# Attention phase of a vision tower: thin matmuls set between dense ones, two buffers for the transposed input, three unread matmuls per batch

## The chip, the cores and the metric

One core of one Trainium2 chip runs the whole program. The metric is the device time of one execution in microseconds. Less than 0.5% (10 us) is about what a measurement of this kernel cannot tell from no change.

## The reference

A token stage makes x0 (32 batches of 128 tokens by 1024) from state-space kernels. A class row is set in front of each batch, and then come an attention layer, a mixture of low-rank experts, a second attention by similarity, and a quantized feed-forward layer. Only the first attention layer matters here:

```
h = h + attn(layernorm(h))                       # h: 32 x 129 x 1024
qk = x @ Wqk.T + b ; v = x @ Wv.T + b            # 8 heads of 16
attn = softmax(q @ k.T) / sqrt(128)              # per head, 129 keys
out = (attn @ v) @ Wo.T + Wo_b
```

## The kernel before

The program has a token phase (to about 222 us of the profile), the attention phase `attend_phase` (to about 718 us), and a last phase for the rest. Only the attention phase is changed.

It treats one batch of 128 tokens at a time, as a software pipeline written by hand. Each engine has a list of stages with an offset; the helper `pipeline` walks through steps i, and in step i each stage (name, offset) is called for batch i + offset, in the order of the list. The engine's instructions are issued in just that order, so a stage that waits for a semaphore holds up all that stands behind it on its engine. Steps begin at -3 and are unrolled by two, so buffers are chosen by k, the parity of the batch. Batches count from 0 to 31.

The stages that matter, with their lines:

- SyncE (the SP queue) issues all transfers: `store_pair`(-5) L753, `load`(3) L728 brings x0 for the first normalization into one of two buffers, `turn_h`(1) L740 and `turn_l`(1) L745 transpose the two 16-bit halves of the normalized input into `xTh` and `xTl`, `store`(-3) L749 writes the residual sum x1, `reload`(0) L734 brings x0 once more for the residual sum, then `quant_out` L724 in even steps and `quant_in` L718 in odd ones, for the quantizer of later weights that runs alongside. `load` waits until batch b - 2 was normalized; `reload(b)` waits for x1 of batch b - 2, that is for `residual` in the same step; `turn_h(b)` waits for the V projection of batch b - 1, since there is one buffer xT.
- TensorE (PE): `project_q`(0) and `project_kv`(0) make q, k, v of one batch with 24 matmuls of 128 columns each (L774, L779; helper `column`); `turn_o`(-2) L845 transposes the attention output; `turn_p`(-1) L802 transposes the probabilities; `out_project`(-2) is L854 to L857, for each half of 512 columns three dense matmuls and one for the bias with 3 rows; `score0`, `score1` L810 are the scores; `mean_x`(-4) L838, L839 are 16 matmuls with one column; `values`(-1) L827 multiplies probabilities and values, 8 matmuls with 17 columns. `project_q` waits for `mean_out`, `turn_o(b)` for the residual of batch b - 1, `values(b)` for `kv` of batch b + 1, which `keep` gives.
- ScalarE (ACT): `keys`(0) L914 takes q and k out of the accumulator, `exps`(-1) L922 and L924, `o_out`(-2) L909, `p_out`(-1) L894, `norm_x`(2), `norm_1`(-3), `high`(2), `high_1`(-4), `integers`(0) L930.
- VectorE (DVE): `stats_1`(-3) and `norm_a`(3) are sums for the two normalizations (lines of a helper, L680 to L686: by the tile `at_st` and the order of the list it can be seen which is which); `o_low`(-2) L1111, `low_1`(-4) L1107; `keep`(0) L1098 and L1101 takes v and the class column out of the accumulator; `quantum`(0) L1072 to L1080 is the quantizer, long in even steps; `residual`(-2) L1089; `mean_out`(-4) L1153; `softmax`(0) L1135 to L1144 finds the row maxima; `norm_o`(-1) L1121 to L1130; `x_low`(2) L1116.
- GpSimd raises the variances to the power -1/2.

The orders of the lists before:

```
SP:  store_pair, load, turn_h, turn_l, store, reload, ffn_in, bias_rows, quant_out, quant_in
PE:  project_q, turn_o, project_kv, turn_p, out_project, score0, mean_x, score1, values
ACT: high_1, exps, o_out, keys, norm_x, p_out, norm_1, high, integers, sizes
DVE: stats_1, o_low, low_1, keep, norm_a, prepare, quantum, residual, mean_out, softmax, norm_o, x_low
```

In the first eight steps SP also brings the expert weights in (`ffn_in`), between `reload` and the quantizer's transfers.

Of the kernel before, what the change touches and what calls it, by code (L numbers as in the profile page):

```python
# [23 lines left out]
F16 = mybir.dt.float16  # L24
# [4 lines left out]
P = 128  # L29
B, T, N, D = 32, 128, 64, 1024  # L30
KT = D // P
HEADS, HD = 8, 16
# [48 lines left out]
def capped(count):  # L81

    return min(count, B) if isinstance(count, int) else count
# [6 lines left out]
def pipeline(eng, stages, head, tail, total=B, unroll=2):  # L90

    offsets = [offset for _, offset in stages]

    def step(turn, k, static):
        for stage, offset in stages:
            if not static or 0 <= unroll * turn + k + offset < total:
                stage(unroll * turn + k + offset, turn + (k + offset) // unroll, (k + offset) % unroll)

    for i in range(-max(offsets), head):
        step(i // unroll, i % unroll, True)
    with eng.Fori(head // unroll, tail // unroll) as turn:
        for k in range(unroll):
            step(turn, k, False)
    for i in range(tail, total - min(offsets)):
        step(i // unroll, i % unroll, True)
# [484 lines left out]
def attend_phase(nc, w, ident, carried, dram):  # L592

    with ExitStack() as ctx:
# [26 lines left out]
        ones = sb("ones", [P, 1])  # L621
        xl = sb("xl", [P, D])
        xT = sb("xT", [P, KT, P])
        pair16 = xT[:].rearrange("p a b -> p (a b)").bitcast(F16).rearrange("p (k a b) -> p k a b", k=2, a=KT)
        eo, kus, kb = sb("eo", [P, 2]), sb("kus", [P, 2]), sb("kb", [P, 2])
        bo3, ones3 = sb("bo3", [3, D], BF16), sb("ones3", [3, P], BF16)
        wpair = sb("wpair", [P, 2, 2, KT, P], F16)
# [9 lines left out]
        y = ps("y", [P, D])  # L637

        with ExitStack() as sub:
# [13 lines left out]
            prologue = {"qc": scores[:, 0, 0:1], "kc": scores[:, 1, 0:1], "vc": scores[:, 4, :],  # L653
                        "crow": small[:, 0:2 * P + 2 * HEADS], "U": y[:, 0:KT * 2 * HEADS]}
            xh, xlow = xp[:, 0:D], xp[:, D:2 * D]
            xTh, xTl = pair16[:, 0], pair16[:, 1]
            free = w["wqkv"][:].rearrange("p j t k -> p (j t k)")
            PK = HEADS * KEYS
            p = [free[:, i * PK:(i + 1) * PK].rearrange("p (h k) -> p h k", h=HEADS) for i in range(2)]
# [28 lines left out]
            with nc.Block() as block:  # L688
                @block.sync
                def _(sp):  # L690
# [45 lines left out]
                    def turn_h(b, turn, k):  # L736
                        sp.wait_ge(s["ones16"], 1)
                        sp.wait_ge(s["xh"], b + 1)
                        sp.wait_ge(s["qkv"], b + 1)
                        sp.dma_start_transpose(xTh, xh).then_inc(s["xTh"], 16)  # L740

                    def turn_l(b, turn, k):
                        sp.wait_ge(s["ones16"], 1)
                        sp.wait_ge(s["xlow"], b + 1)
                        sp.dma_start_transpose(xTl, xlow).then_inc(s["xTl"], 16)  # L745

                    def store(b, turn, k):
                        sp.wait_ge(s["x1"], b + 1)
# [16 lines left out]

                @block.tensor
                def _(pe):
                    def column(b, j):
                        out = qkv[:, j, :] if j < 2 else vnew
                        for kt in range(KT):  # L770
                            for part in range(2):
                                l, r = ((wpair[:, part, j, kt, :], xTh[:, kt, :]) if j < 2 else
                                        (xTh[:, kt, :], wvp[:, part, kt, :]))
                                pe.matmul(out, l, r, start=(kt == 0 and part == 0), stop=False)  # L774
                        if j == 0:
                            pe.wait_ge(s["xTl"], 16 * (b + 1))
                        for kt in range(KT):
                            l, r = ((wpair[:, 0, j, kt, :], xTl[:, kt, :]) if j < 2 else (xTl[:, kt, :], wvp[:, 0, kt, :]))
                            last = pe.matmul(out, l, r, start=False, stop=(kt == KT - 1))  # L779
                        return last  # L780

                    def project_q(b, turn, k):
                        pe.wait_ge(s["xTh"], 16 * (b + 1))
                        if isinstance(b, int) and b == 0:
                            pe.wait_ge(s["wlow"], 1)
                        after(pe, s["qk"], b)
                        after(pe, s["mean"], b - 4)
                        column(b, 0)

                    def project_kv(b, turn, k):  # L790
                        column(b, 1)
                        after(pe, s["kv"], b)
                        after(pe, s["o2"], b - 1)
                        if isinstance(b, int) and b == 0:
                            pe.wait_ge(s["wlow"], 2)
                        column(b, 2).then_inc(s["qkv"], 1)

                    def turn_p(b, turn, k):
                        pe.wait_ge(s["p"], b + 1)
# [20 lines left out]
                        pe.wait_ge(s["s0"], b + 1)  # L820
                        pairs(b, 1)

                    def values(b, turn, k):
                        pe.wait_ge(s["pT"], b + 1)
                        pe.wait_ge(s["kv"], capped(b + 2))
                        for h in range(HEADS):
                            last = pe.matmul(small[:, h * (HD + 1):(h + 1) * (HD + 1)], pT[:, h, :],  # L827
                                             vall[:, bass.ds(b, 1), :, h].rearrange("p a e -> p (a e)"),
                                             start=True, stop=True)
                        last.then_inc(s["pv"], 1)  # L830

                    def mean_x(b, turn, k):
                        pe.wait_ge(s["xl1l"], b + 1)
# [10 lines left out]
                        after(pe, s["x1"], b)  # L844
                        pe.transpose(y[:, 0:P], ao[:], ident[:]).then_inc(s["aot"], 1)  # L845

                    def out_project(b, turn, k):
                        pe.wait_ge(s["aoTl"], b + 1)
                        if isinstance(b, int) and b == 0:
                            pe.wait_ge(s["wlow"], 3)  # L850
                            pe.wait_ge(s["bo3"], 48)
                        for half in range(2):
                            cols = slice(half * 512, half * 512 + 512)
                            pe.matmul(y[:, cols], aoTh[:], wop[:, 0, cols], start=True, stop=False)  # L854
                            pe.matmul(y[:, cols], aoTh[:], wop[:, 1, cols], start=False, stop=False)
                            pe.matmul(y[:, cols], aoTl[:], wop[:, 0, cols], start=False, stop=False)
                            last = pe.matmul(y[:, cols], ones3[:], bo3[:, cols], start=False, stop=True)  # L857
                        last.then_inc(s["y"], 1)
                    cT = w["class_xT"]
                    for j, name in enumerate(("wq", "wk")):  # L860
                        for kt in range(KT):
# [9 lines left out]
                    for c, flat in enumerate((w["flat_q"], w["flat_k"])):  # L871
                        for kt in range(KT):
                            last = pe.matmul(prologue["U"].rearrange("p (t c h) -> p t c h", t=KT, c=2)[:, kt, c, :],
                                             flat[:, kt * P:(kt + 1) * P], both[:, c, :], start=True, stop=True)
                    last.then_inc(s["U"], 1)
                    pipeline(pe, [(project_q, 0), (turn_o, -2), (project_kv, 0), (turn_p, -1), (out_project, -2), (score0, 0),
                                  (mean_x, -4), (score1, 0), (values, -1)], 8, 28)

                @block.scalar
                def _(act):  # L880
# [28 lines left out]
                        act.activation(aoTh[:], y[:, 0:P], ACT.Copy).then_inc(s["aoTh"], 1)  # L909

                    def keys(b, turn, k):
                        act.wait_ge(s["qkv"], b + 2)
                        after(act, s["s1"], b)
                        act.activation(qT[:], qkv[:, 0, :], ACT.Identity, bias=bqk[:, 0:1], scale=unscale[:])  # L914
                        for parity in range(2):
                            last = act.activation(kEO[:, parity, :], qkv[:, 1, :], ACT.Identity, bias=kb[:, parity:parity + 1],
                                                  scale=kus[:, parity:parity + 1])
                        last.then_inc(s["qk"], 1)
# [13 lines left out]
                    def sizes(b, turn, k):  # L932

                        if isinstance(b, int) and b >= B - KT:
                            if b == B - KT:
                                act.wait_ge(s["ffn"], 16 * (KT + KT + RT))
                            for t in range(2 * (b - B + KT), 2 * (b - B + KT) + 2):
# [3 lines left out]
                    act.activation(wvp[:, 0, :, 0:P], w["wqkv"][:, 2], ACT.Copy, scale=wscale[:, 0:1]).then_inc(s["whi"], 1)  # L941
                    act.activation(wop[:, 0], w["wo"], ACT.Copy, scale=wscale[:, 0:1]).then_inc(s["whi"], 1)
                    act.wait_ge(s["consts"], 1)
                    pipeline(act, [(high_1, -4), (exps, -1), (o_out, -2), (keys, 0), (norm_x, 2), (p_out, -1), (norm_1, -3),
                                   (high, 2), (integers, 0), (sizes, -5)], 8, 28)

                @block.gpsimd
# [37 lines left out]
                @block.vector  # L985
                def _(dve):
                    dve.memset(ones16[:], 1.0).then_inc(s["ones16"], 1)
                    dve.memset(tick[:], 0.0).then_inc(s["qkv"], 1)
                    go = Chain(dve, s["dve"])
                    ts, tt, stt = dve.tensor_scalar, dve.tensor_tensor, dve.scalar_tensor_tensor  # L990

# [102 lines left out]
                        stats(dve, "l1", b, x1[k], st1, mv1, ve1)  # L1094

                    def keep(b, turn, k):
                        dve.wait_ge(s["qkv"], b + 2)
                        dve.scalar_tensor_tensor(cs[:, :, bass.ds(b, 1), :].rearrange("p c a h -> p c (a h)"),  # L1098
                                                 vnew[:, P:].rearrange("p (c h) -> p c h", c=2), uun[:], cb[:],
                                                 ALU.mult, ALU.add).then_inc(s["cs"], 1)  # L1100
                        dve.scalar_tensor_tensor(vall[:, bass.ds(b, 1), 0:HD, :].rearrange("p a e h -> p h (a e)"),  # L1101
                                                 vnew[:, 0:P].rearrange("p (h e) -> p h e", h=HEADS), usv[:], bvs[:],
                                                 ALU.mult, ALU.add).then_inc(s["kv"], 1)
# [47 lines left out]
                    def mean_out(b, turn, k):  # L1151
                        dve.wait_ge(s["meant"], b + 1)
                        dve.tensor_scalar(mean[:, :, bass.ds(b, 1)], means.unsqueeze(2), 1.0 / X_SCALE, None, ALU.mult)\  # L1153
                           .then_inc(s["mean"], 1)
                    pipeline(dve, [(stats_1, -3), (o_low, -2), (low_1, -4), (keep, 0), (norm_a, 3), (prepare, 3), (quantum, 0),
                                   (residual, -2), (mean_out, -4), (softmax, 0), (norm_o, -1), (x_low, 2)], 8, 28)


        with ExitStack() as sub:
# [982 lines left out]
```

## Time and profile before

| | |
|---|---|
| median of 3 runs | 1918.04 us (1918.02 to 1925.49) |
| profiled execution, its own time | 1921.32 us |
| its span, first to last instruction | 1919.6 us |
| granted TensorE clock, mean of the span | 0.898 |
| busy: PE, DVE, ACT, POOL | 1700.9, 1451.4, 813.3, 165.2 us |
| attention phase, 222 to 718 us | 496.0 us, PE busy 435.95 us, clock 0.79 |

Busy times are sums of instructions. A granted clock of 1.00 is 2.4 GHz and 0.50 is 1.2 GHz; a value between is a mean over a stretch that had both. In a time line a row gives start, duration, engine, line, operation, output and inputs; a bracket at its end says how long the engine had stood idle before it and what released it. SPq is the queue of SyncE; the durations there are those of the issuing, not of the transfer.

### The profile page before, as it was taken

How to read it: one execution, taken by the hardware profiler on the slowest of the kernel's cores; microseconds unless marked ns; L12 is line 12 of the kernel's file. 1: busy time of each engine (PE TensorE's matmuls, PEld its weight loads, DVE VectorE, ACT ScalarE, POOL GpSimd, SP SyncE). 2: the span in 40 equal slices, each digit the busy share in tenths (PEclk: the TensorE clock that was granted, in tenths of full speed). 3: DMA queues.
4: the chain of work that ended last, by engine and by line, in shares of the span. 5: the costliest groups of instructions: out<-in, count | busy, mean ns of one | idle time of the engine just before them, and what ended most of it. 6: DMA issues, size and time to landing. Idle time of an engine off the chain costs nothing. (4 is left out here: it accounts for less than half of the span.)

```text
span 1919.6 us, 36414 instructions
## 1 busy us (share of the span) xinstructions
PE 1700.9 (89%) x13835; PEld 1138.1 (59%) x13835; DVE 1451.4 (76%) x3102; ACT 813.3 (42%) x1339; POOL 165.2 (9%) x286
## 2 busy tenths in 40 slices
PE   2577988899999958899999999999999999999852
PEld 1466877687888846555556565655555555555411
DVE  7999766788888846267878787878787878787754
ACT  6699455577666753022323232323222222222210
POOL 1000011122212110000000000000000000000000
PEclk7798887789878865999999999999999999999966
DMA  1255489878777835332524242423333333333210
GB/s 47 64 144 123 127 224 234 232 232 230 229 213 227 228 119 110 88 77 62 105 62 100 66 94 70 88 76 85 80 81 84 76 88 73 91 73 94 48 41 14
DMA packets 353724, 220.58 MB, mean 115 GB/s; under 512 B 299872, under 2 KB 321648, under 8 KB 353648
## 3 DMA queue, kind: packets, MB, share of 16 engines
q1 hardware_dynamic: 353344, 219.42, 45.2%
q8 instruction: 49, 0.80, 0.2%
q10 hardware_dynamic: 304, 0.13, 0.1%
q14 instruction: 27, 0.22, 0.0%
HBM read 76.56 MB, written 71.64 MB: 77 GB/s over the span
## 5 line engine op out<-in xcount | busy, mean ns | idle before, releaser
L1773 ACT ACTIVATE tw_q<-tw_yb 128x1024 bf16<-128x1024 f32 x32 | 33.8, 1057 | 430.4 <-DVE tw_yb L1514 430.4
L1622 PE MATMUL tw_h<-w_quant,tw_qT 128*128 128x512 bf16 x512 | 119.1, 387 | 12.5 <-DMA tw_qT<-tw_q 6.8
L1690 PE MATMUL tw_h<-w_quant,tw_q2T 128*128 128x512 bf16 x512 | 120.4, 390 | 10.3 <-DMA tw_q2T<-tw_q 10.3
L774 PE MATMUL at_qkv<-at_xT,at_wpair 128*128 128x128 f16 x1024 | 101.6, 278 | 23.7 <-DVE at_mean L1153 23.0
L1785 POOL TENSOR_TENSOR tw_s<-tw_v,tw_mhalf 128x1 f32<-128x1 f32 x32 | 48.6, 1519 | 758.1 <-DVE tw_v L1525 758.1
L774 PEld LDWEIGHTS at_qkv<-at_xT,at_wpair 128*128 128x128 f16 x1024 | 95.6, 133 | 26.2 <-issue 21.5
L256 PE MATMUL tok_out<-w_ffn,tok_g 128*128 128x256 f32 x192 | 63.7, 416 | 41.4 <-DVE w_ffn L404 28.0
L1745 ACT ACTIVATE tw_hb<-tw_hb 128x1024 f32<-128x1024 f32 x32 | 33.8, 1057 | 156.5 <-DVE tw_hb L1875 156.5
L1611 PE MATMUL tw_y<-w_ffn,tw_xT 128*128 128x512 f16 x256 | 97.3, 380 | 0.0
L1612 PE MATMUL tw_y<-w_ffn,tw_xT 128*128 128x512 f16 x256 | 97.3, 380 | 0.0
L1678 PE MATMUL tw_y<-w_ffn,tw_uTh 128*128 128x512 f16 x256 | 97.2, 380 | 0.0
L1613 PE MATMUL tw_y<-w_ffn,tw_xT 128*128 128x512 f16 x256 | 97.0, 379 | 0.0
L1611 PE MATMUL tw_y<-w_ffn 128*128 128x512 f16 x256 | 97.0, 379 | 0.0
L1612 PE MATMUL tw_y<-w_ffn 128*128 128x512 f16 x256 | 97.0, 379 | 0.0
L1613 PE MATMUL tw_y<-w_ffn 128*128 128x512 f16 x256 | 97.0, 379 | 0.0
L1680 PE MATMUL tw_y<-w_ffn,tw_uTl 128*128 128x512 f16 x256 | 97.0, 379 | 0.0
L1679 PE MATMUL tw_y<-w_ffn,tw_uTh 128*128 128x512 f16 x256 | 97.0, 379 | 0.0
L1622 PEld LDWEIGHTS tw_h<-w_quant,tw_qT 128*128 128x128 bf16 x512 | 50.5, 99 | 76.4 <-DMA tw_qT<-tw_q 14.7
L1690 PEld LDWEIGHTS tw_h<-w_quant,tw_q2T 128*128 128x128 bf16 x512 | 51.1, 100 | 74.3 <-DMA tw_q2T<-tw_q 10.8
L1919 DVE TENSOR_SCALAR tw_sums<-tw_rrs 1x1 f32 (+1 forms) x32 | 4.5, 142 | 117.9 <-PE tw_ubank L1660 117.9
L1599 PE MATMUL tw_ubank<-w_ffn 128*128 128x128 f16 x512 | 87.9, 221 | 5.5 <-DMA w_ffn<-xp_scratch 3.5
L1600 PE MATMUL tw_ubank<-w_ffn 128*128 128x128 f16 x512 | 87.9, 221 | 0.0
(570 smaller groups left out, 5010.1 us busy)
## 6 DMA issues: line engine op xcount, KB each, us to landing
w_quant<-x_scratch SPq DMA_DIRECT2D x64, 512.0 KB, 4.1
x_scratch<-tok_st SPq DMA_DIRECT2D x64, 256.0 KB, 4.3
x_scratch<-w_quant SPq DMA_DIRECT2D x32, 512.0 KB, 2.9
xp_scratch<-w_quant SPq DMA_DIRECT2D x32, 512.0 KB, 4.3
tw_x<-x_scratch SPq DMA_DIRECT2D x32, 512.0 KB, 4.5
out<-tw_ob SPq DMA_DIRECT2D x32, 512.0 KB, 5.1
w_ffn<-in_L_ffn_w SPq DMA_DIRECT2D x32, 256.0 KB, 4.2
w_ffn<-in_L_ffn_W_org SPq DMA_DIRECT2D x8, 512.0 KB, 5.2
```

What stands on the lines that cost most here:

```text
L256: pe.matmul(out[i % 2][:, j, :], g1[i % 4][:, j].rearrange("p a b -> p (a b)"), ee[i % 4][:, j, :], start=True, stop=False)
L774: pe.matmul(out, l, r, start=(kt == 0 and part == 0), stop=False)
L1599: pe.matmul(ubank[:, j, :], hi, xT[odd][:, kt, :], start=(kt == 0), stop=False)
L1600: pe.matmul(ubank[:, j, :], hi, xT[odd][:, KT + kt, :], start=False, stop=False)
L1611: pe.matmul(y[:, cols], xT[odd][:, kt, :], hi, start=(kt == 0), stop=False)
L1612: pe.matmul(y[:, cols], xT[odd][:, kt, :], lo, start=False, stop=False)
L1613: pe.matmul(y[:, cols], xT[odd][:, KT + kt, :], hi, start=False, stop=False)
L1622: last = pe.matmul(h[:, cols], qT[:, kt, :], w["w1"][:, kt, cols], start=(kt == 0), stop=(kt == KT - 1))
L1678: pe.matmul(y[:, cols], uTh[:, j, :], hi, start=False, stop=False)
L1679: pe.matmul(y[:, cols], uTh[:, j, :], lo, start=False, stop=False)
L1680: last = pe.matmul(y[:, cols], uTl[:, j, :], hi, start=False, stop=(j == RT - 1))
L1690: last = pe.matmul(h[:, cols], q2T[:, kt, :], w["w3"][:, kt, cols], start=(kt == 0), stop=(kt == KT - 1))
```

## The change

- PE: `out_project` is cut into `out_bias` (the two bias matmuls, now first in their accumulations), `out_a` and `out_b` (three dense matmuls each); `values` into `values_a` and `values_b` of four heads each; `project_kv` into `project_k` and `project_v`. The stages are put into another order, with thin ones between dense ones. A new stage `spare_work` makes three matmuls of 512 columns into a part of the accumulator that nobody reads.
- xT: two buffers in memory that is free in this phase (`c_room`), used in turn, in place of one. The count `qkv` starts at 2 in place of 1, so that `turn_h(b)` waits for the V projection of batch b - 2.
- `project_k` gives a count `qkr` of its own, for which `keys` waits in place of V's.
- ACT: `exps` is put ahead of `high_1`, `keys` ahead of `o_out`, `p_out` ahead of `norm_x`.
- DVE: `keep` is put behind `norm_a` and `quantum`, `mean_out` ahead of `softmax` as the one behind `keep`, `x_low` ahead of `norm_o`, and `residual` last.
- SP's order is not changed.

```diff
             xh, xlow = xp[:, 0:D], xp[:, D:2 * D]
-            xTh, xTl = pair16[:, 0], pair16[:, 1]
+            xT16 = [w["room"][:, k, :].bitcast(F16).rearrange("p (k a b) -> p k a b", k=2, a=KT) for k in range(2)]
             free = w["wqkv"][:].rearrange("p j t k -> p (j t k)")
...
                         sp.wait_ge(s["qkv"], b + 1)
-                        sp.dma_start_transpose(xTh, xh).then_inc(s["xTh"], 16)
+                        sp.dma_start_transpose(xT16[k][:, 0], xh).then_inc(s["xTh"], 16)
 
...
                         sp.wait_ge(s["xlow"], b + 1)
-                        sp.dma_start_transpose(xTl, xlow).then_inc(s["xTl"], 16)
+                        sp.dma_start_transpose(xT16[k][:, 1], xlow).then_inc(s["xTl"], 16)
 
...
                 def _(pe):
-                    def column(b, j):
+                    def column(b, j, k):
+                        xTh, xTl = xT16[k][:, 0], xT16[k][:, 1]
                         out = qkv[:, j, :] if j < 2 else vnew
...
                         after(pe, s["mean"], b - 4)
-                        column(b, 0)
-
-                    def project_kv(b, turn, k):
-                        column(b, 1)
+                        column(b, 0, k)
+
+                    def project_k(b, turn, k):
+                        column(b, 1, k).then_inc(s["qkr"], 1)
+
+                    def project_v(b, turn, k):
                         after(pe, s["kv"], b)
...
                             pe.wait_ge(s["wlow"], 2)
-                        column(b, 2).then_inc(s["qkv"], 1)
+                        column(b, 2, k).then_inc(s["qkv"], 1)
 
...
 
-                    def values(b, turn, k):
-                        pe.wait_ge(s["pT"], b + 1)
-                        pe.wait_ge(s["kv"], capped(b + 2))
-                        for h in range(HEADS):
+                    def values(b, part):
+                        for h in range(4 * part, 4 * part + 4):
                             last = pe.matmul(small[:, h * (HD + 1):(h + 1) * (HD + 1)], pT[:, h, :],
...
                                              start=True, stop=True)
-                        last.then_inc(s["pv"], 1)
+                        return last
+
+                    def values_a(b, turn, k):
+                        pe.wait_ge(s["pT"], b + 1)
+                        pe.wait_ge(s["kv"], capped(b + 2))
+                        values(b, 0)
+
+                    def values_b(b, turn, k):
+                        values(b, 1).then_inc(s["pv"], 1)
 
...
 
-                    def out_project(b, turn, k):
+                    def out_bias(b, turn, k):
                         pe.wait_ge(s["aoTl"], b + 1)
...
                             cols = slice(half * 512, half * 512 + 512)
-                            pe.matmul(y[:, cols], aoTh[:], wop[:, 0, cols], start=True, stop=False)
-                            pe.matmul(y[:, cols], aoTh[:], wop[:, 1, cols], start=False, stop=False)
-                            pe.matmul(y[:, cols], aoTl[:], wop[:, 0, cols], start=False, stop=False)
-                            last = pe.matmul(y[:, cols], ones3[:], bo3[:, cols], start=False, stop=True)
-                        last.then_inc(s["y"], 1)
+                            pe.matmul(y[:, cols], ones3[:], bo3[:, cols], start=True, stop=False)
+
+                    def out_half(half):
+                        cols = slice(half * 512, half * 512 + 512)
+                        pe.matmul(y[:, cols], aoTh[:], wop[:, 0, cols], start=False, stop=False)
+                        pe.matmul(y[:, cols], aoTh[:], wop[:, 1, cols], start=False, stop=False)
+                        return pe.matmul(y[:, cols], aoTl[:], wop[:, 0, cols], start=False, stop=True)
+
+                    def spare_work(b, turn, k):
+                        if isinstance(b, int) and b < 2:
+                            return
+                        pe.wait_ge(s["pT"], b + 1)
+                        for n in range(3):
+                            pe.matmul(big[:, 4:8, :].rearrange("p a b -> p (a b)"), wop[:, 0, 0:P], wop[:, 0, 0:512], start=True, stop=True)
+
+                    def out_a(b, turn, k):
+                        out_half(0)
+
+                    def out_b(b, turn, k):
+                        out_half(1).then_inc(s["y"], 1)
                     cT = w["class_xT"]
...
                     last.then_inc(s["U"], 1)
-                    pipeline(pe, [(project_q, 0), (turn_o, -2), (project_kv, 0), (turn_p, -1), (out_project, -2), (score0, 0),
-                                  (mean_x, -4), (score1, 0), (values, -1)], 8, 28)
+                    pipeline(pe, [(project_q, 0), (project_k, 0), (turn_o, -2), (turn_p, -1), (score0, 0), (out_bias, -2),
+                                  (project_v, 0), (mean_x, -4), (score1, 0), (spare_work, -1), (out_a, -2), (values_a, -1), (out_b, -2),
+                                  (values_b, -1)], 8, 28)
 
...
                     def keys(b, turn, k):
-                        act.wait_ge(s["qkv"], b + 2)
+                        act.wait_ge(s["qkr"], b + 1)
                         after(act, s["s1"], b)
...
                     act.wait_ge(s["consts"], 1)
-                    pipeline(act, [(high_1, -4), (exps, -1), (o_out, -2), (keys, 0), (norm_x, 2), (p_out, -1), (norm_1, -3),
+                    pipeline(act, [(exps, -1), (high_1, -4), (keys, 0), (o_out, -2), (p_out, -1), (norm_x, 2), (norm_1, -3),
                                    (high, 2), (integers, 0), (sizes, -5)], 8, 28)
...
                     dve.memset(ones16[:], 1.0).then_inc(s["ones16"], 1)
-                    dve.memset(tick[:], 0.0).then_inc(s["qkv"], 1)
+                    dve.memset(tick[:], 0.0).then_inc(s["qkv"], 2)
                     go = Chain(dve, s["dve"])
...
                     def keep(b, turn, k):
-                        dve.wait_ge(s["qkv"], b + 2)
+                        dve.wait_ge(s["qkv"], b + 3)
                         dve.scalar_tensor_tensor(cs[:, :, bass.ds(b, 1), :].rearrange("p c a h -> p c (a h)"),
...
                            .then_inc(s["mean"], 1)
-                    pipeline(dve, [(stats_1, -3), (o_low, -2), (low_1, -4), (keep, 0), (norm_a, 3), (prepare, 3), (quantum, 0),
-                                   (residual, -2), (mean_out, -4), (softmax, 0), (norm_o, -1), (x_low, 2)], 8, 28)
+                    pipeline(dve, [(stats_1, -3), (o_low, -2), (low_1, -4), (norm_a, 3), (prepare, 3), (quantum, 0), (keep, 0),
+                                   (mean_out, -4), (softmax, 0), (x_low, 2), (norm_o, -1), (residual, -2)], 8, 28)
 
```

## Rows read from the trace of the kernel before

**Rows 1.** Busy time by stretch: length, PE, PEld, DVE, ACT, POOL; then clock, DMA, GB/s.
```profile
372.80:640.30 267.50, 254.41 (x2721) 218.77 (x2723) 224.59 (x570) 180.60 (x368) 56.31 (x120) 0.83 0.78 224
466.60:477.80 11.20, 11.08 (x139) 9.22 (x138) 8.81 (x24) 9.67 (x20) 2.92 (x6) 1.00 0.97 276
690.80:700.40 9.60, 7.29 (x29) 4.30 (x26) 4.90 (x13) 3.31 (x6) 1.42 (x3) 0.50 0.27 109
```

**Rows 2.** The same by stretch for L1089 alone, `residual`: length, busy and count.
```profile
274.60:372.80 98.20, 7.67 (x6) 0.77 0.92 239
372.80:640.30 267.50, 25.62 (x20) 0.83 0.78 224
```

**Rows 3.** Waits of the engines, 372.8 to 640.3: total us, times, longest.
```profile
DVE at_st L680 <- DMA w_quant<-x_scratch: 14.0, 12, 2.3
...
PE at_qkv L774 <- DVE at_mean L1153: 11.8, 6, 2.9
```

**Rows 4.** Waits of the SP queue in the same stretch.
```profile
SPq L739 <- PE at_small L779: 76.2, 20, 5.4
SPq L734 <- DVE w_quant L1089: 47.6, 20, 4.2
```

**Rows 5.** Waits of the engines, 274.6 to 372.8.
```profile
DVE at_st L680 <- DMA w_quant<-x_scratch: 27.6, 6, 6.2
```

**Rows 6.** Time line of the SP queue, two steps of unlike parity.
```profile
453.70 0.35 SPq L734 DMA_DIRECT2D w_quant<-x_scratch  x1
...
456.30 0.36 SPq L728 DMA_DIRECT2D w_quant<-x_scratch  x1
...
601.36 0.34 SPq L734 DMA_DIRECT2D w_quant<-x_scratch  x1
...
604.48 0.35 SPq L728 DMA_DIRECT2D w_quant<-x_scratch  x1
```

**Rows 7.** The load's line L728, 372.8 to 640.3: issue to landing.
```profile
DMA to landing us min/median/max: 4.4/5.3/6.7
```

**Rows 8.** Time line of DVE, first instructions of its stages over more than one step.
```profile
453.52 0.68 DVE L1135 TENSOR_REDUCE at_top<-at_scores 128x4 f32<-128x512 f32 x1
...
455.19 0.29 DVE L1121 TENSOR_TENSOR w_small<-w_small,at_vcs 128x136 f32<-128x136 f32 x1
455.59 0.30 DVE L1125 TENSOR_TENSOR at_o<-at_small,w_small 128x136 f32<-128x136 f32 x1
...
456.37 1.22 DVE L1116 TENSOR_TENSOR w_quant<-at_xl,w_quant 128x1024 f16<-128x1024 f32 x1
457.50 0.68 DVE L680 BATCH_NORM_STATS2 at_st<-w_quant 128x6 f32<-128x512 f32 x1
...
460.57 0.23 DVE L1098 SCALAR_TENSOR_TENSOR at_cs<-at_small,at_uun,at_cb 128x16 f32 x1
460.73 0.45 DVE L1101 SCALAR_TENSOR_TENSOR at_vall<-at_small,at_usv,at_bvs 128x128 f32 x1
461.63 0.69 DVE L680 BATCH_NORM_STATS2 at_st<-w_quant 128x6 f32<-128x512 f32 x1 [0.46 <-DMA w_quant<-x_scratch]
...
463.93 1.28 DVE L1089 SCALAR_TENSOR_TENSOR w_quant<-at_y,at_yun,w_quant 128x1024 f32<-128x1024 f32 x1
...
474.76 0.69 DVE L680 BATCH_NORM_STATS2 at_st<-w_quant 128x6 f32<-128x512 f32 x1 [1.99 <-DMA w_quant<-x_scratch]
...
478.31 1.28 DVE L1089 SCALAR_TENSOR_TENSOR w_quant<-at_y,at_yun,w_quant 128x1024 f32<-128x1024 f32 x1
```

**Rows 9.** Time line of PE, at full clock (475.84) and at half clock.
```profile
475.84 1.96 PE L827 MATMUL at_small<-at_vall,at_pT 128*128 x16
...
690.79 3.58 PE L827 MATMUL at_small<-at_vall,at_pT 128*128 128x17 f32 x16
...
697.15 0.61 PE L854 MATMUL at_y<-at_wop,at_aoTh 128*128 128x512 f16 x1 [1.35 <-DVE at_aoTl L1111]
...
698.54 0.60 PE L857 MATMUL at_y<-at_bo,at_ones 3*128 3x512 bf16 x1
```

More of the change, by code:

```diff
@@ L623, in attend_phase @@
         xT = sb("xT", [P, KT, P])
-        pair16 = xT[:].rearrange("p a b -> p (a b)").bitcast(F16).rearrange("p (k a b) -> p k a b", k=2, a=KT)
         eo, kus, kb = sb("eo", [P, 2]), sb("kus", [P, 2]), sb("kb", [P, 2])
```

## The prediction

> **What bounds the kernel now.** I read the views in this order: busy time by stretch, spacing of one DVE instruction that every batch has once, waits of the engines and of the SP queue, then time lines of SP, DVE and PE over two batches.
>
> The change touches only the attention phase. In its middle, twenty batches take 267.5 us, 13.38 us each; PE is busy for 254 of the 267.5 us, DVE for 225, and the granted clock is 0.83, a mix of the two levels, 2.4 and 1.2 GHz [rows 1, 2]. So at first sight PE at a half-lowered clock is the bound. But one whole PE step, `project_q` to the end of `values`, takes 11.2 us where the clock is full [rows 1]; the other batches are not long through matmuls alone. The waits say what else there is. PE stands 11.8 us for `mean_out` (L1153), which comes right behind `residual` on DVE; DVE itself stands 14.0 us, in 12 of the 20 steps, for x0 to land (L680, `norm_a`) [rows 3]; and the SP queue stands in every step, in all 47.6 us, at `reload` (L734), which waits for DVE's `residual` (L1089), as well as 76.2 us at `turn_h` for the projections of PE [rows 4]. In the six steps ahead of these the wait for x0 is there every time, 27.6 us in all [rows 5]; those six take 98.2 us [rows 2].
>
> Put in a ring: SP works in order. `reload(i)` waits for `residual(i-2)`, which is in DVE's step i. Behind it SP issues quantizer transfers and `store_pair`, then in its next step `load(i+4)`; DVE's `norm_a` of that next step waits for that load; and further down that step stands the next `residual`. The reader is to see that this ring, not PE alone, is close to setting the pace. From `reload` to `load` on SP are 2.60 us in one kind of step (453.70 to 456.30) and 3.12 us in the other (601.36 to 604.48), mean 2.86 [rows 6]; the reload itself goes out 0.2 us after the residual, whose place is just ahead of `softmax` at 453.52 [rows 6, 8]; the load lands after 4.4, 5.3 or 6.7 us (least, median, most) [rows 7]. Residual to `norm_a` is thus 0.2 + 2.86 + 5.3 = 8.36 us; the trace shows 8.1 us directly, 453.5 to 461.63 [rows 8]. From `norm_a` to the end of `residual` are 3.58 us (461.63 to 463.93 + 1.28) in one kind of step and 4.83 us (474.76 to 478.31 + 1.28) in the other, mean 4.21 [rows 8]. The ring takes 12.57 us, against 13.38 us per batch: 0.8 us of slack.
>
> **The change part by part.** *DVE's order* is the part that costs. `residual` goes from ahead of `mean_out` and `softmax` to the very end of the step, and `keep` from ahead of `norm_a` to behind it. Both moves put work inside the ring, between `norm_a` and `residual`: `keep` 0.61 us (460.57 to 460.73 + 0.45), `softmax` 1.67 (453.52 to 455.19), `norm_o` 1.18 (455.19 to 456.37), `x_low` 1.13 (456.37 to 457.50); `mean_out` is under 0.1 [rows 8]. Sum 4.59 us. What is left on DVE between `residual` and the next `norm_a` is `stats_1`, `o_low` and `low_1`, 3.07 us (457.50 to 460.57) [rows 8], against 8.36 us that the load needs. DVE, which before had 7 us of other work there, will stand some 5 us in each step. SP's order is not changed, so nothing sends the load sooner. The ring becomes 12.57 + 4.59 = 17.16 us.
>
> The ring has one link per load behind a residual: `residual(0)` is in step 2 and load(31) in step 28, so 26 links, the 6 + 20 of the two stretches [rows 2]. In the twenty: 17.16 - 13.38 = 3.78 us, 75.6 in all. In the six, where the load is waited for already, the whole 4.59 counts: 27.5. Sum 103 us. For the landing I take the median 5.3; at 4.4 it is 18 us less in the twenty, at 6.0 (half way to the most) 14 more.
>
> *PE's order.* `values_a` still waits for `kv` of batch i, that is for `keep`, which now comes behind `norm_a` and so behind the load. From the end of `keep` DVE has `softmax`, `x_low` and 0.40 us (455.19 to 455.59) of `norm_o`, 3.20 us, until it needs the values [rows 8]. In that time PE must do both halves of `values` and three dense matmuls between them. At full clock eight values take 1.96 us (475.84) and three dense ones, at half of what they take at the low clock, about 0.7 (estimate): 2.7 us, hidden. At half clock they take 3.58 us (690.79) and 1.39 (697.15 to 698.54) [rows 9], at the clocks of [rows 1]: 4.97 us, 1.77 more than is covered. Which it is hangs on the wait ahead of it. PE's step up to that place is at most 11.2 - 1.96 = 9.2 us from `project_q`, which can begin some 2 us before the residual's end, while `keep` ends about 8.36 + 3.4 = 11.8 us after it: a wait of 3 to 5 us, longer than the longest that PE has now for `mean_out` (2.9 us) [rows 3]. I expect the clock to have fallen in most steps and take two thirds of 1.77 us, 1.2 per step: 26 times, 31 us; both ends (0 and 46 us) stay in the range.
>
> *The rest comes out at nothing.* The three spare matmuls are 0.7 us at full and 1.39 at half clock; they stand between `score1` and the wait for `keep`, which covers them; without it they would cost some 20 to 40 us over 30 steps. Bias first and V behind it: V now stands behind `out_bias`, which waits for `o_low`, which stands on DVE behind `stats_1` and on ACT behind `keys`; that is a few us after the residual, still ahead of the load's landing. The two buffers of xT take away SP's 76.2 us at `turn_h` [rows 4], but SP then stands at `reload` anyway; the transposes go out right behind the load, in the same queue, and are wanted a step later. If they slow the load, that lies within the landing's spread. `keys` set free by K alone and ACT's new order: ACT has been busy 181 of 267.5 us [rows 1] and stays off the ring. `mean_out` ahead of `softmax` takes PE's 11.8 us away [rows 3], replaced by the longer wait at `values_a`. Past step 28 no load is left; I take nothing there, with 10 us either way.
>
> Sum: 103 + 31 = 134 us on the profiled execution's 1921.3 us, 2055; the median of the runs is 3.3 us lower, so 2052 us.
>
> **The rivals.** *Faster: PE's clock decides.* If x0 landed within the 3.07 us that DVE leaves it, the pace would be PE's: 11.2 us at full clock plus 0.7 of spare work, 11.9 against 13.38, so 20 x 1.5 = 30 us less, and perhaps as much as 45 with the six: 1875 to 1890 us. For it speaks the mean clock of 0.83. Against it: the load is issued only 2.6 to 3.1 us after `reload` and has never landed in under 4.4 [rows 6, 7]. It would decide only if residual to landing fell from 8.36 to about 3 us. Chance 0.05. The Trainium skill, "TensorE: Matmul & The Clock Gate", section "Why this matters for your kernels", asks for matmuls with no long idle gaps between them, or the clock drops to half; by that rule the spread thin matmuls would bring this gain. The trace agrees that the clock moves between these levels; the same rule turns against the change if PE gets the new wait.
>
> *Much slower: PE never gets warm.* If the wait kept the clock down all through the step, PE's 11.9 us would grow by the ratio of the values, 3.58/1.96, to about 22 us and PE would carry the ring: 20 x 8.6 and 6 x 5 us more, some 200, 2120 us. Against it: in the present kernel the dense projections bring the clock back in each step (the stretch at 1.00 in [rows 1]). Chance 0.05.
>
> *No change to be seen*: the 4.59 us fall into slack that I have not found, 1918 us, 0.02. *Slower, but by less than 77 us*: the burst ahead of the load thins out, landing in under 4 us with PE warm, 1960 to 1995 us: 0.05.
>
> **How the numbers follow.** The forecast has 0.83. Its own ends: landing 4.4 and PE warm, 1918 + 85 = 2003; landing 6.0 and PE cold, 1918 + 103 + 14 + 46 = 2081. With a little for the steps past the last load the range is 1995 to 2085. Less than 0.5% (10 us) is about what a measurement of this kernel cannot tell from no change. Faster 0.05, same 0.02, slower 0.83 + 0.05 + 0.05 = 0.93.
>
> **What would show it.** In the changed kernel: `residual` spaced by 17 to 19 us in the middle; DVE waiting for x0 at `norm_a` in every step, about 5 us each, over 100 us in all; SP's wait at `turn_h` gone and that at `reload` about 9 us a step; no PE wait for `mean_out`, but one of 3 us or more at `values` for `keep`; a clock no better than now. I am wrong if DVE's wait for x0 stays under 1 us a step, if a load is issued ahead of the residual of the step before it, or if `residual` is spaced by 12 us.

## The result and the profile after

The changed kernel takes 2074.64 us (2068.7 to 2079.57), against 1918.03 us: ratio 1.0816, 95% interval 1.0793 to 1.0839. It is 157 us slower; 2052 us were predicted, in a range of 1995 to 2085. The profiled execution has a span of 2069.4 us, 149.8 more than before.

The first view is `residual` (here line L1113) by stretch: length, its busy time and count, clock, DMA share, GB/s. Between the same batches as [rows 2], six steps take 132.6 us where they took 98.2, and twenty take 382.2 where they took 267.5, 19.1 us each.

```profile
276.60:409.20 132.60, 7.66 (x6) 0.73 0.65 177
409.20:791.40 382.20, 25.62 (x20) 0.77 0.57 158
```

That is 34.4 + 114.7 us. With 2.0 more ahead of the first residual and 1.4 less behind the 26th the span's 149.8 us are complete: all that lies outside these 26 links adds up to 0.6 us. The second row of the view of all engines (PE, PEld, DVE, ACT, POOL) answers to [rows 1]. DVE has the same work as before, 225.7 us against 224.6, in a stretch 115 us longer; the clock in it fell from 0.83 to 0.77.

```profile
409.20:791.40 382.20, 303.70 (x2802) 256.59 (x2800) 225.71 (x571) 186.07 (x370) 41.44 (x120) 0.77 0.57 158
```

The waits in the twenty steps (total us, times, longest) answer to [rows 3, 4]; those of DVE are all it has.

```profile
DVE at_st L679 <- DMA w_quant<-x_scratch: 72.7, 20, 5.0
DVE at_aoTl L1135 <- ACT at_aoTh L933: 41.6, 20, 2.6
DVE at_o L1149 <- PE at_small L827: 33.3, 20, 2.0
...
PE at_small L827 <- DVE at_vall L1125: 74.3, 20, 5.6
...
SPq L733 <- DVE w_quant L1113: 192.4, 20, 10.5
```

DVE waits for x0 in every step (L679), and for PE's values in every step (L1149). SP's wait at `turn_h` is gone, that at `reload` (L733) has grown from 47.6 to 192.4 us. PE no longer waits for `mean_out`, but it waits 3.7 us a step for `keep` (L1125). One turn of the ring on DVE, from one residual to the next:

```profile
579.70 1.28 DVE L1113 SCALAR_TENSOR_TENSOR w_quant<-at_y,at_yun,w_quant 128x1024 f32<-128x1024 f32 x1
...
584.16 0.29 DVE L1135 TENSOR_TENSOR at_aoTl<-at_y,at_aoTh 128x128 f16<-128x128 f32 x1 [1.34 <-ACT at_aoTh L933]
584.37 1.22 DVE L1131 TENSOR_TENSOR w_quant<-w_quant 128x1024 f16<-128x1024 f32 x1
590.26 0.69 DVE L679 BATCH_NORM_STATS2 at_st<-w_quant 128x6 f32<-128x512 f32 x1 [4.67 <-DMA w_quant<-x_scratch]
...
593.81 0.44 DVE L1125 SCALAR_TENSOR_TENSOR at_vall<-at_small,at_usv,at_bvs 128x128 f32 x1
...
599.22 0.30 DVE L1149 TENSOR_TENSOR at_o<-at_small,w_small 128x136 f32<-128x136 f32 x1 [1.98 <-PE at_small L827]
...
600.07 1.28 DVE L1113 SCALAR_TENSOR_TENSOR w_quant<-at_y,at_yun,w_quant 128x1024 f32<-128x1024 f32 x1
```

On SP in the same turn: the reload right behind the residual's end, the load 3.13 us later, the transposes right behind it. (Before, `turn_h` went out 4.21 us behind the load in the step of 456.30 and 2.17 us in the next.) The load's issue to landing follows (least, median, most of the twenty); it answers to [rows 7].

```profile
581.14 0.34 SPq L733 DMA_DIRECT2D w_quant<-x_scratch  x1
...
584.27 0.35 SPq L727 DMA_DIRECT2D w_quant<-x_scratch  x1
584.73 2.13 SPq L739 DMA_TRANSPOSE c_room<-w_quant  x1
...
DMA to landing us min/median/max: 5.5/5.8/6.5
```

And on PE: the last dense matmul of `out_a` at full speed (0.38 us), a wait of 5.31 us, then values and the dense ones between them at the durations of the lower clock (0.63).

```profile
588.80 0.38 PE L868 MATMUL at_y<-at_wop,at_aoTl 128*128 128x512 f16 x1
594.50 1.88 PE L827 MATMUL at_small<-at_vall,at_pT 128*128 x8 [5.31 <-DVE at_vall L1125]
...
597.03 0.63 PE L868 MATMUL at_y<-at_wop,at_aoTl 128*128 128x512 f16 x1
597.46 1.73 PE L827 MATMUL at_small<-at_vall,at_pT 128*128 x8
```

### The profile page after: what moved, and what is told of

Same layout as the page of the kernel before. It is cut to its first block and busy times, and to the rows that moved or that the text cites. A ratio compares the mean times of both kernels' runs of the same rounds, so it can differ in the third digit from the quotient of the medians.

```text
span 2069.4 us, 36523 instructions
## 1 busy us (share of the span) xinstructions
PE 1757.9 (85%) x13864; PEld 1182.5 (57%) x13925; DVE 1453.1 (70%) x3102; ACT 816.9 (39%) x1339; POOL 146.7 (7%) x286
## 5 line engine op out<-in xcount | busy, mean ns | idle before, releaser
L827 PE MATMUL at_small<-at_vall,at_pT 128*128 (+1 forms) x512 | 101.7, 339 | 114.2 <-DVE at_vall L1125 114.0
L827 PEld LDWEIGHTS at_small<-at_vall,at_pT 128*128 128x128 f32 x512 | 105.6, 295 | 138.4 <-issue 134.6
L679 DVE BATCH_NORM_STATS2 at_st<-w_quant 128x6 f32<-128x512 f32 x64 | 44.5, 695 | 119.0 <-DMA w_quant<-x_scratch 117.0
L1646 PE MATMUL tw_h<-w_quant,tw_qT 128*128 128x512 bf16 x482 | 114.6, 392 | 14.0 <-DMA tw_qT<-tw_q 6.8
L1714 PE MATMUL tw_h<-w_quant,tw_q2T 128*128 128x512 bf16 x481 | 112.8, 388 | 12.1 <-DMA tw_q2T<-tw_q 10.3
L774 PE MATMUL at_qkv<-c_room,at_wpair 128*128 128x128 f16 x1024 | 108.8, 289 | 0.3 <-DMA c_room<-w_quant 0.3
L774 PEld LDWEIGHTS at_qkv<-c_room,at_wpair 128*128 128x128 f16 x1024 | 102.4, 139 | 0.5 <-DMA c_room<-w_quant 0.4
```

The costliest lines, as they stand in the source:

```text
L1646: last = pe.matmul(h[:, cols], qT[:, kt, :], w["w1"][:, kt, cols], start=(kt == 0), stop=(kt == KT - 1))
L1714: last = pe.matmul(h[:, cols], q2T[:, kt, :], w["w3"][:, kt, cols], start=(kt == 0), stop=(kt == KT - 1))
```

## The experiments

**The ring opened in the changed kernel.** `reload` goes out one step later, so that SP never stands for a residual of the same step.

```diff
-(store, -3), (reload, 0),
+(store, -3), (reload, -1),
```

> The changed kernel with one number altered: SP's reload has offset -1 in place of 0, so it goes out one step later and finds its residual already done; DVE's and PE's new orders stay. Theory (ring of residual, reload, load, norm_a, residual): the load no longer follows the residual of the step before, DVE's wait for x0 falls from 72.7 us in the twenty middle steps to under 15, residual is spaced by 12 to 13.2 us there in place of 19.1, and the time is 1875 to 1915 us. Rival (the new PE order, the spare matmuls or the lower clock cost the time by themselves): the spacing stays above 17 us and the time above 2030 us.

Measured: 1875.31 us, ratio to the kernel before 0.9778 (0.9762 to 0.9794). All twenty steps take 240.9 us, 12.0 each. The row of all engines over them, PE's largest wait, and the waits of DVE, all that it has:

```profile
357.30:598.20 240.90, 227.46 (x2813) 189.69 (x2812) 224.12 (x571) 182.92 (x371) 52.16 (x120) 0.99 0.90 250
...
PE at_small L827 <- DVE at_vall L1125: 9.4, 10, 1.3
...
DVE at_st L679 <- DMA w_quant<-x_scratch: 3.3, 8, 0.7
...
DVE at_aoTl L1135 <- ACT at_aoTh L933: 1.7, 2, 1.5
```

DVE works 224 of 241 us and waits for 5, none of it for PE. PE is busy as long, 227 us, but it waits for DVE (9.4 us, for `keep`); so DVE sets the pace now, with PE close behind. The clock is 0.99 of full. One number on SP is worth 199 us: the cost of the change lay in the ring, and with the ring open the same new orders beat both kernels.

**The ring opened in the kernel before.** The same edit of SP's list.

> The kernel before with the same one number altered on SP. Theory: the ring had only 0.8 us of slack and the load was waited for in 12 of 20 middle steps and in all six ahead of them, so a little is won: DVE's wait for x0 in the middle (14.0 us) goes to under 3 us, spacing 12.6 to 13.2 in place of 13.4, time 1890 to 1912 us. Rival (PE at the lowered clock alone set the pace before): same time, 1913 to 1923 us.

Measured: 1907.88 us, ratio 0.9935 (0.9912 to 0.9957); the twenty steps take 13.0 us each. The time and the spacing are the theory's; the wait for x0 fell from 14.0 to 5.9 us, not under 3. The ring held the kernel before back a little, by 11 us, which is hardly more than a measurement can tell; what is left is PE, busy 253 of 261 us at a clock of 0.85.

```profile
363.10:623.90 260.80, 252.72 (x2746) 218.20 (x2745) 223.61 (x569) 182.94 (x371) 56.27 (x120) 0.85 0.78 232
...
DVE at_st L680 <- DMA w_quant<-x_scratch: 5.9, 5, 1.9
```

**DVE's new order alone.** The kernel before, with the last list of the diff and nothing else.

> The kernel before with the new order of DVE's list alone; PE, ACT, SP and the single xT are as before. Theory: the moved DVE stages carry most of the change: residual spaced by 17.2 to 18.2 us in the middle, DVE's wait for x0 over 60 us there, time 2020 to 2050 us. Rival (PE's order and spare work carry it): 1910 to 1940 us.

Measured: 2054.84 us, ratio 1.0708 (1.069 to 1.0726), 5 us above what was expected; 18.4 us per step, where 17.2 to 18.2 were expected. All waits of DVE:

```profile
DVE at_st L680 <- DMA w_quant<-x_scratch: 116.1, 20, 6.3
DVE at_o L1125 <- PE at_small L827: 17.3, 20, 0.9
```

These 136 us are most of the change's 157. The way from the residual's end to `norm_a` is that of the changed kernel, 8.95 us a step against 8.94; what the other orders add to DVE's lies between `keep` and the use of the values, 3.86 us here and 4.66 there. The load landed after 5.8 us here as well (5.6 to 6.5), with a single buffer.

**All but DVE's order.** The changed kernel with DVE's old list.

> The changed kernel with DVE's list in its old order; PE's and ACT's new orders, the spare matmuls and the two xT buffers stay. Theory: the ring is the old one, 12.6 us, and PE stays warmer: residual spaced by 12.4 to 13.2 us in the middle, time 1880 to 1920 us. Rival (PE's order costs by itself): 1960 us or more.

Measured: 1982.78 us, ratio 1.0328 (1.0311 to 1.0345); not the theory's 1880 to 1920 but the rival's 1960 or more. The steps take 15.8 us. The waits of DVE in twenty of them:

```profile
DVE at_cs L1122 <- PE at_small L779: 37.7, 20, 3.5
DVE w_quant L1113 <- PE at_y L868: 28.8, 15, 4.1
DVE at_aoTl L1135 <- ACT at_aoTh L933: 13.1, 20, 1.1
```

None is for x0. With `keep` early, DVE stands for V, which PE's new order puts behind `out_bias`, and with `residual` early it stands for `out_b`, which PE now has last but one. So PE's new order needs DVE's; the two costs, 136 and 64 us, are not parts of a sum. ACT's order, the buffers and the spare matmuls are new in this run too; that the 64 us are PE's order is read from the waits and not from a run of that order alone.

**More spare work.** Eighteen spare matmuls per batch where the change has three.

```diff
-for n in range(3):
+for n in range(18):
```

> The changed kernel with 18 spare matmuls per batch in place of 3, which fill PE's wait for keep. In the changed kernel the values start at half clock in most steps and DVE stands 33.3 us in the twenty middle steps for them (L1149). Theory (the values lie in the ring and are late only because the wait let the clock fall): that wait goes under 15 us, the granted clock in the middle rises from 0.77 above 0.9, and the time falls by 20 to 35 us, to 2040 to 2055 us; the wait for x0 stays. Rival 1 (the clock does not matter to the ring at all): within 6 us of 2075. Rival 2 (the spare matmuls cost what they take): 15 x 0.22 us x 30, 2120 us or more.

Measured: 2064.41 us, ratio 1.0763 (1.0732 to 1.0794). The sense is the theory's, the size is about a third of it. DVE's wait for the values fell from 33.3 to 18.8 us, not under 15, and the clock rose from 0.77 to 0.88, not above 0.9. DVE waited 20 us longer for x0:

```profile
410.80:781.80 371.00, 333.19 (x3103) 255.75 (x3102) 225.57 (x571) 186.66 (x370) 49.85 (x120) 0.88 0.59 163
...
DVE at_st L679 <- DMA w_quant<-x_scratch: 92.3, 20, 6.2
...
DVE at_o L1149 <- PE at_small L827: 18.8, 15, 2.0
```

With the clock higher, one leg of the ring is shorter: from `keep` to the use of the values 3.96 us in place of 4.66. DVE's wait for `aoTh` also fell, from 41.6 to 24.3 us, but it lies in the time that the load needs (9.06 us from the residual's end to `norm_a`, against 8.94), so DVE only waits longer for x0 instead. The 10 us are at the edge of what the intervals tell.

**No spare work.** The changed kernel without `spare_work`.

```diff
-(score1, 0), (spare_work, -1), (out_a, -2),
+(score1, 0), (out_a, -2),
```

> The changed kernel without the three spare matmuls per batch. Theory (they stand in PE's wait for keep, which covers them): within 8 us of 2075, rather slower than faster, since the clock falls sooner. Rival (they cost 0.7 to 1.39 us a batch uncovered): 2035 to 2055 us.

Measured: 2085.42 us, ratio 1.0870 (1.0842 to 1.0898): 11 us slower, a little more than the 8 expected at most. The three matmuls cost nothing and give some back.

**The load ahead of store_pair** in the changed kernel.

```diff
-[(store_pair, -5), (load, 3), (turn_h, 1),
+[(load, 3), (store_pair, -5), (turn_h, 1),
```

> The changed kernel with SP's load put ahead of store_pair in its list, so that it is issued 0.6 us sooner and 512 KB less stand ahead of it in its queue. Theory (the ring sets the pace, and each us from residual to landing counts fully): residual to norm_a gets 0.6 to 2.2 us shorter, residual is spaced by 17 to 18.5 us in the middle in place of 19.1, time 2015 to 2058 us. Rival (x0 is only waited for because something else is late): no change, 2069 to 2081 us.

Measured: 2055.64 us, ratio 1.0736 (1.0701 to 1.0771), 19 us less than the changed kernel; 18.5 us per step in place of 19.1. The load goes out 2.49 us behind the reload, where it was 3.13. Landing is unchanged (5.4, 5.9, 6.6 us). Of the 0.66 us per step 0.53 are between the residual's end and `norm_a`, a little under the 0.6 expected at least, and 0.14 in the wait for the values: what moves the load moves the kernel.

```profile
571.27 0.35 SPq L733 DMA_DIRECT2D w_quant<-x_scratch  x1
...
573.76 0.36 SPq L727 DMA_DIRECT2D w_quant<-x_scratch  x1
```

**No spare work with the ring open.** The kernel of 1875 us without `spare_work`.

> The kernel with reload one step later (1875 us), without the three spare matmuls. There DVE sets the pace (busy 224 of 241 us) and PE waits 9 us in twenty steps for keep, at a clock of 1.00. Theory (the spread thin matmuls alone hold the clock; PE is not the bound): within 6 us of 1875, clock in the middle above 0.95. Rival (the spare matmuls are what holds the clock): clock under 0.9 and 1885 us or more.

Measured: 1906.24 us, ratio 0.9938 (0.9915 to 0.996). The rival is right: without the three matmuls the clock is 0.88, and 31 us are lost. No wait of PE for `keep` is longer than 2.0 us here.

```profile
364.10:633.80 269.70, 245.67 (x2742) 208.79 (x2741) 224.29 (x571) 183.08 (x370) 51.81 (x120) 0.88 0.79 222
```

**The transposes behind the landing.** In the changed kernel the transposes wait for a count that `norm_a` raises with its first instruction.

```diff
 sp.wait_ge(s["xh"], b + 1)
+if not isinstance(b, int) or b < B - 2:
+    sp.wait_ge(s["x0in"], b + 1)
 sp.wait_ge(s["qkv"], b + 1)
...
-dve.bn_stats(st[:, 0, :], src[:, 0:D // 2])
+first = dve.bn_stats(st[:, 0, :], src[:, 0:D // 2])
+if tag == "ln" and (not isinstance(done, int) or done >= 2):
+    first.then_inc(s["x0in"], 1)
```

> The changed kernel in which the two transposes, which SP sends right behind the load of x0, wait until DVE has begun norm_a, that is until this load has landed. In the changed kernel the load lands after 5.8 us (median) where it took 5.3 before. Theory (the transposes, sent sooner thanks to the second buffer, slow the load that stands in the ring): landing 4.4 to 5.3 us, residual to norm_a 7.7 to 8.5 us in place of 8.94, time 2045 to 2065 us. Rival (what SP sends ahead of the load sets its landing): landing 5.6 us or more, time within 6 us of 2075.

Measured: 2078.99 us, ratio 1.0847 (1.0808 to 1.0886), not to be told from the changed kernel. The time is the rival's, the landing is neither's: it fell to 5.4 us, the way from the residual's end to `norm_a` to 8.66 and the middle steps to 18.8, but the stage's first residual came 10 us later, which gave it back. So the transposes account for some 0.4 us of the landing; that they carry the whole rise to 5.8 is not shown, as the next row's 5.1 is still above the 4.4 of [rows 7].

```profile
DMA to landing us min/median/max: 5.1/5.4/6.7
```

**One buffer with the ring open.** The kernel of 1875 us with a single buffer for the transposed input.

```diff
-... for k in range(2)]
+... for k in (0, 0)]
...
-dve.memset(tick[:], 0.0).then_inc(s["qkv"], 2)
+dve.memset(tick[:], 0.0).then_inc(s["qkv"], 1)
...
-dve.wait_ge(s["qkv"], b + 3)
+dve.wait_ge(s["qkv"], b + 2)
```

> The kernel with reload one step later (1875 us), with one buffer for the transposed input again (turn_h waits for the V projection of the batch before). Theory: transposes can go out only behind V, and need some 6 us from there until they have landed, while PE has 5.4 us of other work until it wants them; PE waits 0.5 to 1.5 us per step for them, the clock falls at times, and the time is 1885 to 1910 us. Rival (the second buffer does not matter): within 6 us of 1875.

Measured: 1961.54 us, ratio 1.0229 (1.0193 to 1.0265); slower than that kernel and than the kernel before. The second buffer is worth 86 us here, far more than expected, and not by PE's wait for transposes. SP stands for V in every step and, being in order, brings all behind it late; DVE then waits for x0 and for the transposes that free its own buffers. This explains a part of its 14.4 us a step; how the rest comes about stays open.

```profile
SPq L738 <- PE at_small L779: 141.0, 20, 14.0
...
DVE at_aoTl L1135 <- ACT at_aoTh L933: 18.8, 10, 2.6
DVE at_st L679 <- DMA w_quant<-x_scratch: 15.4, 10, 2.2
DVE w_quant L1140 <- DMA c_room<-w_quant: 11.8, 9, 1.4
```

**The load first with the ring open.** The kernel of 1875 us with load ahead of `store_pair`.

> The kernel with reload one step later (1875 us), and load ahead of store_pair on SP. Theory: with the ring open DVE sets the pace (busy 224 of 241 us, wait for x0 only 3.3 us), so a load 0.6 us sooner is worth next to nothing where it won 19 us in the closed ring: within 5 us of 1875. Rival (the load still counts): 1860 to 1868 us.

Measured: 1874.12 us, ratio 0.978 (0.9747 to 0.9813): no difference. The same 0.6 us that were worth 19 us in the closed ring are worth nothing in the open one.

## Why the prediction was right, and where it was off

**The ring** is shown: opening it at `reload` takes 199 us off the changed kernel, moving the load by 0.6 us moves the closed ring and not the open one, and DVE's order alone brings 136 of the 157 us. Its four legs, as means over the twenty middle steps:

| leg on DVE | predicted | measured |
|---|---|---|
| residual's end to `norm_a` | 8.36 | 8.94 |
| `norm_a`, quantizer, `keep` | 3.54 | 3.43 |
| `keep`'s end to the use of the values | 3.20 + 1.2 | 4.66 |
| from there to the residual's end | 2.06 | 2.09 |
| sum | 18.36 | 19.12 |

The residual was to be spaced by 17 to 19 us; it is 19.1, just beyond.

**The six early steps** were put at 27.5 + 6 x 1.2 = 34.7 us and took 34.4. That they agree so closely is in part luck: from `norm_a` to the residual's end they grew by 6.14 us a step (4.10 to 10.24) where 5.79 were forecast, and from the residual's end to `norm_a` they shrank by 0.40 (12.26 to 11.86) where nothing was forecast. The twenty were put at 75.6 + 24 = 99.6 and took 114.7: this is where 15 of the 23 us between 2052 and 2075 come from. Some 7 more are no term of the ring: the median was put 3.3 us under the profiled execution, and it came out 3.4 above it (2071.19).

Two terms were too small. The way from the residual's end to `norm_a` is 8.94 us in place of 8.36, 12 us in twenty steps. The landing in it was taken at its old median, 5.3 us; it is 5.8. The prediction allowed for transposes that slow the load only as spread; the run that held them back shows 0.4 us of it. The 8.36 us were set beside one step of the kernel before, 8.1; the other kind of step in [rows 8] has 9.55 (463.93 + 1.28 to 474.76), with a wait for the load as well, and the mean of the twenty was 9.18. So the old ring stood closer to the pace than 0.8 us, and the 11 us of the run that opened it fit that. The second term is the wait for the values, taken at two thirds of 1.77 us, 1.2; the leg has 4.66 - 3.20 = 1.46, 5 us in twenty steps. After most of PE's waits for `keep` the clock had fallen before the values began. This wait is not PE's new order alone: with DVE's order alone the same leg is 3.86 us, 0.66 above 3.20.

**DVE's idle time** ahead of `norm_a` was to be some 5 us a step, over 100 in all, and for x0 alone. It is 3.6 us for x0, 72.7 in all, and 2.1 us for `aoTh` at `o_low` (L1135). PE's new order has `turn_o` behind `project_k`, and at half clock that pushes `o_low` back, into time in which DVE would have waited for the load anyway: with DVE's order alone there is no wait for `aoTh` and 5.8 us a step for x0. The sum, 5.7, was nearly right, its split was not. PE's wait for `keep` (3 to 5 us; 3.7), SP's at `reload` (about 9; 9.6) and the clock (no better; 0.77) came as forecast.

**"The rest comes out at nothing" failed** in two places. The spare matmuls are not neutral: they are worth 11 us in the changed kernel and 31 us where the ring is open. And PE's order is not free without DVE's: on DVE's old list the rest of the change costs 64 us, where DVE waits for V and `out_b`.

**The rival that was faster** had the right condition and size: it asked for x0 to be there in time and gave 1875 to 1890 us; with the ring open the kernel takes 1875. Its bound was to be PE at 11.9 us a step; it is DVE, at 12.0, with PE close behind. The Trainium skill, "TensorE: Matmul & The Clock Gate", section "Why this matters for your kernels", asks for no long idle gaps between matmuls. The runs agree: with PE's wait at 9 us in twenty steps and the spare work in it the clock is 0.99, and with waits of 3.7 us a step it is 0.77. They also go further: without the spare work, in the open ring, no wait of PE for `keep` is longer than 2.0 us, and the clock is still only 0.88. The rival by which PE would carry the ring at 22 us a step did not come: in each of the twenty steps the last dense matmul of `out_a` is back at 0.38 us, the duration at full clock.

## What to carry to other kernels

Before a stage is moved to the end of an engine's list, look for what stands in order behind a wait for it on another engine or queue, and whether the moved stage's own engine waits for that in the next step; a transfer's issue and landing then lie in a ring with all that was moved in. Here one offset on the queue, not the order of the matmuls, decided between 8% slower and 2% faster. Work that keeps the matmul engine's clock up shows its full worth only once the wait that holds the engine is gone: 31 us in place of 11.

## What the runs showed of the hardware that was not expected

Three matmuls of 512 columns per batch, whose result nobody reads, decided the clock: 0.99 with them and 0.88 without, 31 us. Transposes sent right behind a load raised its landing by some 0.4 us although they were issued later on the same queue (5.8 us, and 5.4 where they were held until it had landed). Their own issuing on SP took 2.13 us there in the step shown; held back, it took 1.28 us in the median.
